# One gather per pair of batches, with its weighted sum and transposition on TensorE, and three moved transfers

## What was changed

The logits stand on 128 partitions (batch of the pair, pick k, slot) instead of 64 per pair, so that each partition owns one picked row. One gather per pair brings 128 whole rows of 4 KB, and one matmul for each block of 128 channels with a selection matrix that holds the weights (`wsel`) makes the weighted sum already transposed. VectorE's head constants are made at the start of the kernel instead of at the end of stage 1; the fold of the first two batches takes 32 transfers, over tiles 18 to 25, instead of 16 over tiles 20 to 23. TensorE makes six matmuls of 512 columns whose result is not used, ahead of stage 1. In the second head the write sum stands ahead of the search for the maxima. The write bias is loaded at tile 25 of the first tail, and so no wait for the last scores stands any longer ahead of the last residual loads; in stage 1 its load waits for other work.

```diff
         def fold_logits(done):
             for q in range(Q):
-                for b in (2, 3):
-                    last = nc.tensor.matmul(fold_to[32 * b:32 * b + 32, q * TQ:(q + 1) * TQ], dup[:, q, :, :],
-                                            lgacc[:, b, :], start=True, stop=True, skip_group_check=True)
+                for b in range(2):
+                    last = nc.tensor.matmul(fold_to[64 * b:64 * b + 64, q * TQ:(q + 1) * TQ], dup[:, q, :],
+                                            lgacc[:, 2 + b, :], start=True, stop=True, skip_group_check=True)
...
         def top_index(dve, t, pr, logit):
...
+            nc.vector.scalar_tensor_tensor(top8[:, 16:20], idx8[:, 0:K], base[:, pr:pr + 1], kmask[:], ALU.add, ALU.mult)\
+                .then_inc(idx_ok, 1)
+            nc.vector.tensor_reduce(gidx[pr][:], top8[:, 16:20], AXX, ALU.max).then_inc(idx_ok, 1)
...
         def top_weights(dve, t, pr):
...
+            nc.vector.scalar_tensor_tensor(top8[:, 16:20], top8[:, 8:12], top8[:, 14:15], kmask[:], ALU.mult, ALU.mult)\
+                .then_inc(w4_ok, 1)
+            nc.vector.tensor_reduce(top8[:, 15:16], top8[:, 16:20], AXX, ALU.add).then_inc(w4_ok, 1)
+            nc.vector.tensor_scalar(wsel[pr][:], wmask[:].rearrange("p b s -> p (b s)"), top8[:, 15:16], None, ALU.mult)\
+                .then_inc(w4_ok, 1)
...
         def gather_rows(pool, t, pr):
-            for k in range(K):
-                pool.indirect_dma_start(out=rowsG[k][h, :], out_offset=None, in_=xn_d[t][0:2 * T * (2 * pr + 2), :],
-                                        in_offset=bass.IndirectOffsetOnAxis(ap=gidx[pr][0:64, k:k + 1], axis=0))\
-                    .then_inc(rows_in[k], 16)
-
-        def sum_rows(dve, t, pr, k):
...
+            rows = xn_d[t].rearrange("(r h) c -> r (h c)", h=2)
+            pool.indirect_dma_start(out=rowsG[pr], out_offset=None, in_=rows[0:T * (2 * pr + 2), :],
+                                    in_offset=bass.IndirectOffsetOnAxis(ap=gidx[pr][:, 0:1], axis=0))\
+                .then_inc(rows_in[pr], 16)
...
             def pe_columns(pe, pr):
-                pe.wait_ge(xb_ok, 2 * K * t + K * pr + K)
-                for j in range(4):
-                    last = nc.tensor.transpose(psX[pr][:, j * P:(j + 1) * P], Xb[:, j * P:(j + 1) * P], ident[:])
+                pe.wait_ge(w4_ok, 4 * (2 * t + pr) + 4)
+                pe.wait_ge(rows_in[pr], 16 * (t + 1))
+                for c in range(NC):
+                    last = nc.tensor.matmul(psX[pr][:, 32 * c:32 * c + 32], rowsG[pr][:, c * P:(c + 1) * P], wsel[pr][:],
+                                            start=True, stop=True, skip_group_check=True)
...
-                written(0)
-                for k in range(K):
-                    if k == 0:
-                        dve.wait_ge(xbt_ps, 1)
-                    sum_rows(dve, t, 1, k)
+                if t == 0:
+                    top_rows(dve, t, 1, logit)
+                    top_index(dve, t, 1, logit)
+                    written(0)
+                    top_weights(dve, t, 1)
+                    written_columns(0)
+                else:
+                    written(0)
+                    top_rows(dve, t, 1, logit)
+                    written_columns(0)
+                    top_index(dve, t, 1, logit)
+                    top_weights(dve, t, 1)
+                workspace(0)
...
                 def _(pe):
-                    pe.wait_ge(c_id, 8)
+                    pe.wait_ge(c_id, 7)
+                    pe.wait_ge(c_dve, 7)
+                    for _ in range(6):
+                        nc.tensor.matmul(ps_nat[:, 0:512], ident[:],
+                                         ident[:].rearrange("p (o i) -> p o i", o=1).broadcast_to([P, 4, P]),
+                                         start=True, stop=True)
...
+                    nexth.pe_columns(pe, 0)
                     pe.wait_ge(lg_ev, B)
-                    pe.wait_ge(hc_dup, 3)
+                    pe.wait_ge(hc_rows, 3)
                     fold_logits(fold_ps)
-                    nexth.pe_columns(pe, 0)
                     nexth.pe_write(pe, 0, 0, NC)
...
+                        if first and m == 25:
+                            nexth.sp_write_bias(sp)
...
                     if first:
-                        wait(sp, sc_ps, NT)
-                        nexth.sp_write_bias(sp)
                         load_residual(NT - 2, 0)
                         store(NT - 4, 0)
                         load_residual(NT - 1, 1)
...
-                        nexth.pe_write(pe, 0, 0, 3)
+                        nexth.pe_write(pe, 0, 0, 4)
                         logits_of(NT - 2)
                         columns_of(NT - 1, 1)
                         logits_summed(NT - 2)
                         wait(pe, y_ok, NT)
                         logits_turned(NT)
+                        nexth.pe_write(pe, 0, 4, 6)
                         logits_of(NT - 1)
                         logits_turned(NT + 1)
                         logits_summed(NT - 1)
-                        nexth.pe_write(pe, 0, 3, 5)
                         logits_turned(NT + 2)
-                        nexth.pe_write(pe, 0, 5, NC)
+                        nexth.pe_write(pe, 0, 6, NC)
```

More of the change, by code:

```diff
@@ L79, in build @@
         sumsq_w = sb("sumsq_w", [P, 32])
-        fold = sb("fold", [P, 2, S])
-        dup = sb("dup", [P, Q, 2, S])
+        fold = sb("fold", [P, S])
+        dup = sb("dup", [P, Q, K * S])
+        kmask = sb("kmask", [P, K])
+        wmask = sb("wmask", [P, 2, S])
+        wsel = [sb(f"wsel_{pr}", [P, 2 * S]) for pr in range(2)]
         tiny = sb("tiny", [P, 4])
@@ L91, in build @@
         nprec = sb("nprec", [P, NC])
-        top8 = sb("top8", [P, 16])
+        top8 = sb("top8", [P, 24])
         idx8 = sb("idx8", [P, 8], mybir.dt.uint32)
-        gidx = [sb(f"gidx_{pr}", [64, K], mybir.dt.uint32) for pr in range(2)]
+        gidx = [sb(f"gidx_{pr}", [P, 1], mybir.dt.uint32) for pr in range(2)]
         base = sb("base", [P, 2])
@@ L112, in build @@
         npq, sumq, npb = cut(48256, 256), cut(48512, P), cut(50688, C)
-        rowsG = [cut(48640 + 512 * k, 512) for k in range(K)]
-        Xb = sb("Xb", [P, 512])
+        rowsG = [cut(48640 + C * pr, C) for pr in range(2)]
         weights = {"wr": (wr_T, [W0[:, 1024 * a:1024 * a + 1024] for a in range(8)]),
@@ L146, in build @@
         c_act = sem("const_act")
-        hc_base, hc_dup, hc_in = (sem(f"head_const_{v}") for v in ("base", "dup", "in"))
+        hc_base, hc_rows, hc_in = (sem(f"head_const_{v}") for v in ("base", "rows", "in"))
         condb = cut1(16384, B * TD)
@@ L296, in top_index @@
             dve.wait_ge(top_ok, 4 * t + 2 * pr + 1)
-            nc.vector.max_index(idx8[h, :], top8[h, 0:8], logit[h, :]).then_inc(top_ok, 1)
+            nc.vector.max_index(idx8[:], top8[:, 0:8], logit).then_inc(top_ok, 1)
             dve.wait_ge(top_ok, 4 * t + 2 * pr + 2)
[L299 to L302, removed]
@@ L355, in build @@
         XbT, t1, tsum, natk, natv, wsT = (
-            [cut(24576 + at + 256 * pr, 256) for pr in range(2)] for at in (0, 512, 1024, 1536, 2304, 2816))
+            [cut(24576 + at + 256 * pr, 256) for pr in range(2)] for at in (256, 768, 1280, 1792, 2304, 2816))
         XbT, wsT = ([v.rearrange("p (c x) -> p c x", c=NC) for v in z] for z in (XbT, wsT))
-        wbb = cut(24576 + 2048, 256)
+        wbb = cut(24576, 256)
         kkz = cut(40960, 1024).rearrange("p (h b s) -> p h b s", h=HP, b=B)
@@ L406, in head @@
             grp_ps, grp_d, grp_a, ob_zero, ob_in = (hsem(x) for x in ("B_ps", "B_dve", "B_act", "bias_zero", "bias_in"))
-            psX = [banks[2 * pr][:, 0:512] for pr in range(2)]
+            psX = [banks[2 * pr][:, 0:256] for pr in range(2)]
             psN = [banks[2 * pr][:, 0:256] for pr in range(2)]
@@ L601, in act_columns @@
                 act.wait_ge(xbt_ps, pr + 1)
[L602 to L606, removed]
+                nc.scalar.activation(XbT[pr].rearrange("p c x -> p (c x)"), psX[pr], ACT.Copy).then_inc(xbt_ok, 1)
             def act_program(act):
@@ L758, in _ @@
                             sp.dma_start(x0T_d[n - 1, :, :], x0T).then_inc(x0_out, 16)
-                    wait(sp, s_ok, NT - 1)
+                    wait(sp, ekv_ok, NT - 1)
+                    wait(sp, euv_ok, NT - 1)
                     nexth.sp_write_bias(sp)
@@ L1008, in build @@
         x1T, lp = cut(43008, C), cut(44032, P)
-        lognat = [cut(44160 + P * i, P).rearrange("p (b h s) -> p b h s", b=B, h=2) for i in range(NC)]
+        lognat = [cut(44160 + P * i, P).rearrange("p (b k s) -> p b k s", b=2, k=K) for i in range(NC)]
         xo = [cut(43008, C), cut(44032, C)]
@@ L1161, in body @@
                             if m == NT - 1:
+                                wait(pe, bias_ok, NT)
                                 nexth.pe_columns(pe, 0)
@@ L1218, in logits_summed @@
                         wait(pe, lp_ok, n + 1)
```

(16 more changed lines are left out.)

144 lines of the change are left out of this document (67 added, 77 removed).

## The program it belongs to

```python
# stage 1: bidirectional wkv over x (4,1024,1024), k = v = fside, gives x0
# then two rounds (NB = 2) on x, with ws (16 slots x 1024) per batch:
for _ in range(NB):
    logits = _rms(x, norm_pre_w) @ compete_w.T + compete_b
    slot_logits = jnp.swapaxes(logits, 1, 2)
    vals, idx = jax.lax.top_k(slot_logits, k_eff)          # 4 of 1024 rows per slot
    wgt = jax.nn.softmax(vals, axis=-1)
    wx = x @ write_w.T + write_b
    gathered = jnp.take_along_axis(wx[:, None], idx[..., None], axis=2)
    written = jnp.einsum('bsk,bskd->bsd', wgt, gathered)
    ws = _rms(ws + written, norm_post_w)
    q = (x @ wq.T + bq).reshape(Bq, Lq, H, hd)
    kk = (ws @ wk.T + bk).reshape(Bq, S, H, hd)
    vv = (ws @ wv.T + bv).reshape(Bq, S, H, hd)
    att = jax.nn.softmax(jnp.einsum('blhd,bshd->bhls', q, kk) * scale, axis=-1)
    ctx = jnp.einsum('bhls,bshd->blhd', att, vv).reshape(Bq, Lq, Dd)
    x_b = ctx @ out_proj_w.T + out_proj_b
    x = _rms(x + x_b, norm_post_w)
return x_in + x
```

## Baseline

| | |
|---|---|
| time, median of 3 | 1033.46 us |
| profiled execution, its time and its span | 1033.91 us, span 1031.8 us |
| mean granted TensorE clock | 0.994 |
| busy PE / DVE / ACT / POOL | 983.6 / 728.4 / 581.9 / 427.5 us |
| 18 to 361 us (stage 1): PE, DVE, POOL busy of 343.00 | 340.60, 340.00, 323.49 us |
| 361 to 421 us (end of stage 1, head 0): PE busy of 60.00 | 55.05 us |
| 421 to 709 us (tail 0): PE busy of 288.00 | 286.54 us |
| 709 to 765 us (end of tail 0, head 1): PE busy of 56.00, granted clock | 46.80 us, 0.94 |
| 765 to 1031.8 us (tail 1): PE busy of 266.80 | 254.49 us |

### Its profile

The page is one execution under the profiler, slowest core; times in us unless marked ns, Lnnn a source line. Parts: engine busy times, 40 slices in busy tenths (PEclk is TensorE's granted clock), DMA queues, the critical chain, the costliest instruction groups (busy, mean ns, idle before and its releaser), DMA issues. The chain is left out here.

```text
span 1031.8 us, 15570 instructions
## 1 busy us (share of the span) xinstructions
PE 983.6 (95%) x5296; PEld 572.3 (55%) x5296; DVE 728.4 (71%) x1049; ACT 581.9 (56%) x987; POOL 427.5 (41%) x189
## 2 busy tenths in 40 slices
PE   3999999999999989999999999999799999999995
PEld 1444444444444446566666666665475666666663
DVE  6999999999999973355555555565533666667666
ACT  3888888888888842245555555556322233332332
POOL 8899999999999730000000000010100233233231
PEclk9999999999999999999999999999899999999999
DMA  5577777777776348358888888984283688888886
GB/s 166 170 228 252 239 230 253 231 239 256 230 247 222 123 128 316 117 182 284 297 293 292 290 296 291 303 264 173 103 336 137 212 284 298 297 291 303 286 295 215
DMA packets 128430, 249.35 MB, mean 242 GB/s; under 512 B 9552, under 2 KB 75984, under 8 KB 128368
## 3 DMA queue, kind: packets, MB, share of 16 engines
q1 hardware_dynamic: 127600, 246.44, 70.5%
q0 software_dynamic: 768, 2.10, 0.8%
HBM read 164.35 MB, written 83.89 MB: 241 GB/s over the span
## 5 line engine op out<-in xcount | busy, mean ns | idle before, releaser
L1144 PE MATMUL bank<-work 128*128 128x256 f32 (+1 forms) x992 | 237.0, 382 | 0.6 <-PEq L1070 0.3
L1181 PE MATMUL bank<-work 128*128 128x512 f32 (+1 forms) x504 | 226.6, 592 | 1.5 <-DVE work L1273 1.5
L953 PE MATMUL bank<-work,ident 128*128 128x512 f32 x384 | 188.6, 614 | 20.3 <-DVE work L840 19.0
L1144 PEld LDWEIGHTS bank<-work 128*128 128x128 f32 x992 | 181.3, 190 | 35.4 <-issue 16.2
L1495 POOL TENSOR_TENSOR work<-work 128x1024 f32<-128x1024 f32 x30 | 70.8, 2359 | 192.0 <-DVE work L1326 192.0
L1181 PEld LDWEIGHTS bank<-work 128*128 128x128 f32 x504 | 95.7, 190 | 95.3 <-issue 92.1
L327 POOL DMA_INDIRECT work<-x_natural_scratch,gidx x16 | 14.7, 917 | 300.9 <-DVE gidx L301 297.3
L1248 DVE TENSOR_TENSOR work<-bank,sbias 128x256 f32<-128x256 f32 x64 | 27.2, 425 | 153.1 <-PE bank L1144 144.1
L953 PEld LDWEIGHTS bank<-work,ident 128*128 128x128 f32 x384 | 65.9, 191 | 105.8 <-issue 78.1
L953 PE MATMUL bank<-work 128*128 128x511 f32 x256 | 121.2, 596 | 0.0
L832 DVE SCALAR_TENSOR_TENSOR work<-work,decay 128x512 f32<-128x512 f32 x128 | 98.9, 830 | 0.0
(11 more groups left out here) (165 smaller groups left out, 1389.2 us busy)
## 6 DMA issues: line engine op xcount, KB each, us to landing
x_natural_scratch<-work SPq DMA_DIRECT2D x64, 512.0 KB, 5.0
work<-x_natural_scratch SPq DMA_DIRECT2D x64, 512.0 KB, 4.8
work<-in_kT SPq DMA_DIRECT2D x32, 512.0 KB, 3.7
work<-in_xT SPq DMA_DIRECT2D x32, 512.0 KB, 3.9
x0T_scratch<-work SPq DMA_DIRECT2D x32, 512.0 KB, 3.2
work<-x0T_scratch SPq DMA_DIRECT2D x32, 512.0 KB, 6.3
x1T_scratch<-work SPq DMA_DIRECT2D x32, 512.0 KB, 3.0
work<-x1T_scratch SPq DMA_DIRECT2D x32, 512.0 KB, 5.8
```

The source lines that it names most:

```text
L953: return nc.tensor.matmul(ps[:, at:at + n], w, v, start=start, stop=not start, skip_group_check=True)
L1144: last = nc.tensor.matmul(ps_s[p], xTb[p][:, c, :], Amat[:, i, :, c * 32:c * 32 + 32], start=(c == 0), stop=(c == NC - 1))
L1181: last = nc.tensor.matmul(ps_o[:, cols], attT[:, k * P:(k + 1) * P], Bmat[k][:, i, cols], start=(k == 0), stop=(k == 1), skip_group_check= ...
```

## Forecast, written ahead of the run

The prediction took TensorE to bound nearly all of the kernel, with VectorE sharing the bound in stage 1. Start 2.0, first head 0.5 and second head 5.5 sum to 8.0 us off 1033.46, or 1025.5 us, range 1022.0 to 1029.5.

## On the chip

The kernel needs nearly the same time, 0.42% less.

The changed kernel takes 1029.36 us (median of 11, 1027.41 to 1032.22) against 1033.63 us for the kernel before, measured beside it (median of 11, 1032.94 to 1035.64). The ratio is 0.9958, with a 95% interval of 0.9948 to 0.9968: faster by 4.3 us. The profiled execution took 1031.34 us, one of the longer of the changed kernel: its four longest (1031.34 to 1032.22 us) have a mean granted clock of 0.992, its three shortest (1027.41 to 1027.58 us) one of 0.995, so what this trace shows of slow matmuls is not in all of them.

A forecast was written before the change was run, and what follows sets the result against it.

The forecast's parts named there:

- the direction: Whole kernel: faster by over 0.2% with chance 0.91, within 0.2% 0.05, slower 0.04.
- Start: Start of stage 1: six dummy matmuls warm TensorE, GpSimd's sum stops waiting 2.04 us, the stage moves up about 2.0 us.
- First head: First head: first pair's columns fill the 1.53 us hole, write product starts at fold's end; net 0.5 us off.
- the second pair's longer columns: First head: eight two-pass matmuls with full weight loads replace four transposes, guessed to cost 1.1 us more.
- Second head: Second head: earlier tail end, shorter wait and faster matmuls, less gather wait and longer columns; net 4.5 to 6, say 5.5 us.
- The last tiles of the tail: Ahead of the second head: loads ahead of stores and no sum of rows end these tiles some 2 us sooner.
- TensorE's 4.18 us wait: Second head: the written sum no longer stands behind the search, so about 3.3 us of this wait go.
- 2.3 us of slow matmuls: Second head: 80 matmuls took 6.88 us against 4.52 us in the first head; 2.3 us should come back.
- the wait for the gather: Second head, second pair: gather asked for later and bringing 4 KB rows makes TensorE stand about 2 us.
- The prediction's rival: Both second pairs: rows land late, TensorE waits, its clock drops, start brings nothing; 1036 us; chance of slower 0.04.

## Review

### Why the prediction was right, and where it was wrong

The prediction was 1025.5 us, 8.0 us less, in a range of 1022.0 to 1029.5 us. The kernel got faster by 4.3 us and its median of 1029.36 us lies just inside the range, 0.14 us from its end. That it does is luck: the direction was right, but the sum was almost double what was gained, and none of its three terms held. The largest also does not add up: the parts given for the second head, 2.0 + 3.3 + 2.3 - 2.0 - 1.1 us, make 4.5 us, and 5.5 us was taken.

**The main cause of the measured gain is the end of the first tail.** With the write bias loaded and summed earlier (and kept in a place of its own) and the eight chunks of the write product placed 4, 2, 2 instead of 3, 2, 3 there, and nothing else changed, the kernel before took 1029.59 us against 1033.50 us, a ratio of 0.9963 (0.9949 to 0.9977), which is the changed kernel's gain within the intervals. VectorE's search for the second pair's rows then starts at 728.75 instead of 732.45 us, and the whole second head hangs on it. A part of this is SyncE's: in the kernel before, a wait for the last scores and the bias load (2.22 us) stood ahead of the last two residual loads, and VectorE waited 0.97 us for residual rows; with the tail's end changed the last of these loads is issued at 707.34 instead of 713.24 us. The change that gives the work its name brings nothing by itself: with one gather per pair and its sum on TensorE, but all moves undone, the kernel took 1033.40 us, ratio 0.9998 (0.9990 to 1.0007). The changed kernel with the whole of the tail's end undone and all else kept was not run; that the tail's end is its main cause too rests on these two runs, and on the others, in which the dummy matmuls and the order brought nothing that the medians show.

**Start, forecast 2.0 us: mis-sized, nothing that can be measured.** The step said that six dummy matmuls would warm TensorE, so that GpSimd's sum, at 28.15 us before, would no longer wait and the whole stage would move up with it. It did start at 26.58 us. What the step left out is that TensorE, once ahead of VectorE, waits longer (2.15 us instead of 1.06 us), and that the granted clock fell behind that wait, to 0.67 in the mean of 29 to 32 us. Stage 1 ended 1.0 us ahead in the trace, where three traces without dummy matmuls are 0.4 to 0.6 us ahead as well. And without the six dummy matmuls the kernel took 1027.80 us, no longer than with them (1029.36 us).

**First head, forecast 0.5 us: wrong in sign by the traces.** The step said that the first pair's columns (the matmuls that make the weighted sum) would fit into the 1.53 us hole ahead of the fold. They took 1.94 us and began only when the gather had landed, 0.68 us into the hole. So the lead of 1.0 us from stage 1 was lost there. Behind it the step held: the write product followed the fold at once and the keys came 1.67 us sooner than before, and the second pair's longer columns cost 1.31 us (1.1 us forecast). Net the trace was 0.36 us ahead behind these columns, less than at the start of the head. With the conversion of the gather alone the trace was 0.4 us ahead at the end of stage 1 and 0.3 us behind after the same columns.

**Second head, forecast 5.5 us: the right stretch, in the main for the wrong reason, and the largest error in size.** Three things were said of it.
- The last tiles of the tail would end some 2 us sooner, by loads ahead of stores and for want of the sum of rows. The loads' half held, was larger, and made the gain that is shown: from the last but one output product to the end of the write product it took 24.2 us before and 20.5 us with only the tail's end changed, chunks included; the stretch from the last but one output product of the tail to the write sum's transposition took 28.35 us before and 24.69 us. The sum of rows did not matter: without it, but with the tail's end as before, the stretch took 28.23 us.
- Of TensorE's 4.18 us wait 3.3 us would go, because the write sum (the write product with its bias) no longer stands behind the search. The wait did fall to 0.60 us. But the search is what the second pair's rows hang on, and putting it behind moved the wait to the gather. The order alone made the kernel before slower, 1035.70 us (ratio 1.0026), with 5.10 us of wait for the sum of rows; and with the search put first again the changed kernel took 1029.52 us (ratio 0.9969), hardly more than with the new order. One gather lands in 4.1 to 4.7 us and needs no sum on VectorE, so the changed kernel can bear the order. As far as the executions tell, it gains some 2 us by it where the clock stays up behind the gather, and nothing where it falls: the five shortest executions of the changed kernel took 1027.41 to 1028.12 us and its other six 1029.36 to 1032.22 us, all of those with the search first 1029.15 to 1030.46 us.
- 2.3 us of slow matmuls would come back. They came back at the keys (80 matmuls in 4.52 us instead of 6.88 us) and went again behind the wait for the gather, 1.69 us long (2 us forecast): 16 matmuls took 1.94 us instead of 1.07 us and 80 took 6.15 us instead of 4.52 us, at a granted clock of 0.50 from 741 to 744 us. From the second pair's columns to the fused matrices this execution took 21.36 us, where four others with the new gather took 18.16 to 18.20 us. Nor was speed at the keys worth much: the kernel without dummy matmuls had them slow (6.01 us) and reached the columns after the same time as the changed kernel (29.70 against 29.66 us), as both hang on the gather. With three blocks of the values product moved ahead of these columns, so that TensorE waited 0.54 us and kept its clock, the kernel took 1026.89 us, ratio 0.9942 (0.9929 to 0.9955). That overlaps the changed kernel's 0.9948 to 0.9968, so this gain is likely but not shown. The prediction priced the wait, and wrote of the clock behind it only in its rival: this is a part of what the sum had too much.

The prediction's rival was that TensorE waits for the gather at the second pair of both heads, its clock drops each time, and the start brings nothing, with 1036 us. It was half right. The start brought nothing and the clock fell behind one wait, but the first head's second pair never waited, and the end of the tail was worth more than both.

The Trainium skill's page "TensorE: Matmul & The Clock Gate", in Part 1, says of the slow phase at a kernel's start that it is "run-variable": the same kernel has different numbers of slow matmuls from run to run. The traces agree: of two kernels with the same start, one took 2.91 us for its second four matmuls and the other 2.35 us.

The second head varies too. A wait of 1.69 us at the second pair's columns was followed by a granted clock of 0.50 in one kernel, and one of 1.83 us at the same place by 4.52 us for 80 matmuls, the full rate, in the kernel with the late bias. Eleven executions of the changed kernel spread over 4.8 us, eleven of the kernel before over 2.7 us.

What stays open is how the gain of the tail's end is shared between the bias and the chunks. In the changed kernel undoing either one left the time as it was (1028.64 us with the bias late, 1029.04 us with the chunks undone). The traces put 1.35 us on the bias and 0.76 us on the chunks, less than the spread of the executions. Neither was tried alone in the kernel before, and there both together shortened the same stretch by 3.66 us, so the two shares do not simply add up. Nor does any run show what decides whether the clock falls at the keys, at the gather, or not at all.

### What to carry to other kernels

Find what the head of the next stage hangs on, here a search that needs the last logits, and clear the few tiles ahead of it: small waits there (0.7 to 1.5 us each) were worth more than a faster way to do what comes behind. Two operations that one engine does in a row for two different waiters can be swapped only if the second waiter has slack; ask what the later one feeds before moving it. A wait that TensorE gets in place of a longer one can cost more than its length, by the slow matmuls behind it (3.2 us here), while slow matmuls ahead of a wait that stays cost nothing. Independent matmuls ahead of a wait for a gather are worth a try: with them the kernel took 1026.89 us against 1029.36 us, though the intervals of the two ratios overlap.

### What the runs showed of the hardware

- The granted TensorE clock fell to 1.2 GHz behind waits of 1.69 and 2.15 us, but not behind one of 1.83 us in another kernel's. With no long wait at all it also fell at the second head's keys, behind waits of 0.60 and 0.54 us (6.01 us for 80 matmuls). In the second head of the changed kernel the fall cost 2.5 us in the two products (1.94 + 6.15 us instead of 1.07 + 4.52 us).
- Sixteen passes of 32 columns, each with a 128x128 float32 weight load, took 1.94 us, 0.12 us each, where four transpositions took 0.66 us in the same place.
- A gather of 128 rows of 4 KB landed 4.1 to 4.7 us after its issue, those of 64 rows of 2 KB in a median of 2.9 us. The profile shows it as 0.94 us of GpSimd. The Trainium skill's page "Perfetto Trace Analysis", section "DMA Instruction — SWDGE (GPSIMD)", says that such an interval ends with the writing of the descriptors and not with the data; the trace agrees, as TensorE was released 4.3 us after the issue at 734.33 us.
